# Self-weight products split by node type and moved around the flag sums and the edge counting

### What does this kernel compute?

```python
x = x + _L0_gnn_ref(_layernorm(x), ...)      # the stage that the change touches
# inside _L0_gnn_ref: 625 nodes, 20000 edges, width 512, 3 edge types, 3 node types
xr = jnp.einsum('nd,rde->rne', x, W_rel)                       # products "Y"
msg = xr[edge_type, edge_src] + b_rel[edge_type]
agg = jax.ops.segment_sum(msg, edge_dst, num_segments=N_NODES) # counting matrices times Y
xs = jnp.einsum('nd,tde->tne', x, W_self)                      # products with the self weights
h_self = xs[node_type, jnp.arange(N_NODES)] + b_self[node_type]
return jax.nn.relu(h_self + agg)
# then an expert layer, two graph convolutions and a second expert layer, all untouched
```

### Which lines change?

The 15 self products are taken apart into three groups of five, one for each node type. Type 0 is put ahead of the flag sums, type 1 stays behind them, and type 2 is put behind the closing of the first counting chunk, ahead of the second. VectorE drains each group at the matching place of its own order; the clearing of the zero operand now comes ahead of type 1. ScalarE's conversion of weight unit 7, which had come ahead of the counting, is put behind the second chunk. The amount of arithmetic is the same.

```diff
--- before.py
+++ after.py
@@ -57,7 +57,7 @@
 
 WORK, ACC = {}, {}
 _n = 0
-for _name, _uses in [("T0", 5), ("Y", 15), ("FLAG", 4), ("SELF", 15), ("AGG", 5), ("T1", 5), ("LG", 2), ("T2", 5),
+for _name, _uses in [("T0", 5), ("Y", 15), ("SELF0", 5), ("FLAG", 4), ("SELF1", 5), ("SELF2", 5), ("AGG", 5), ("T1", 5), ("LG", 2), ("T2", 5),
                      ("LGB", 1), ("LI", 2), ("LIB", 1), ("GT", 4), ("FF", 8 * G0 - NT), ("GB", 5), ("T3", 5),
                      ("DEG", 2), ("AG1", 8), ("T4", 5), ("AG2", 8), ("T5", 5), ("LR", 2), ("LRB", 1),
                      ("POS", 1), ("GX", 2), ("END", 0)]:
@@ -79,7 +79,7 @@
     if k < 3:
         return "work", WORK["Y"] + 5 * (k + 1)
     if k < 6:
-        return "work", WORK["SELF"] + 5 * (k - 2)
+        return "work", WORK[f"SELF{k - 3}"] + 5
     if k < 14:
         kind, g = [("h", 0), ("h", 1), ("o", 0), ("h", 2), ("o", 1), ("h", 3), ("o", 2), ("o", 3)][k - 6]
         return ("work", WORK["FF"] + 8 * (g + 1) - NT) if kind == "h" else ("acc", ACC["MOE"] + 5 * (g + 1))
@@ -503,7 +503,7 @@
                     act.wait_ge(work_drained, WORK["Y"] + NT * r + j + 1)
                     copy(Y[:, 0, NT * r + j, :], ytmp[(NT * r + j) % 3], y_hi)
                 hi_unit(r + 2)
-            for t in range(NR):
+            for t in range(2):
                 hi_unit(t + 5)
 
 
@@ -534,6 +534,8 @@
                 for j in range(NT):
                     act.wait_ge(acc_full, NT * c + j + 1)
                     copy(AC[c % 2][:, 0, j, :], ps[j][0:TP, 0:CW], ac_hi)
+                if c == 1:
+                    hi_unit(7)
             norm("x1")
             norm_apply(1, X, U)
             transposed("T1")
@@ -732,15 +734,20 @@
                 weights(r)
                 for j in range(NT):
                     rows_by(work()[0:TP, :], XT, j, r).then_inc(work_full, 1)
+
+            def own(t):
+
+                weights(NR + t)
+                for j in range(NT):
+                    rows_by(work()[0:TP, :], XT, j, NR + t).then_inc(work_full, 1)
+
+            own(0)
             pe.wait_ge(flags_ready, 1)
             for c0, c1 in FLAGS:
                 pe.matmul(work()[:, 0:(c1 - c0) * ET], ones_h[:, :],
                           in_half[:, c0:c1, :].rearrange("p c n -> p (c n)"),
                           start=True, stop=True).then_inc(work_full, 1)
-            for t in range(NR):
-                weights(NR + t)
-                for j in range(NT):
-                    rows_by(work()[0:TP, :], XT, j, NR + t).then_inc(work_full, 1)
+            own(1)
 
             pe.wait_ge(spans_ready, 1)
             pe.wait_ge(zeros_ready, 1)
@@ -779,7 +786,9 @@
                 for j in range(NT):
                     pe.matmul(ps[j][0:TP, 0:CW], zero[:, 0:TP], zero[:, 0:CW],
                               start=False, stop=True).then_inc(acc_full, 1)
-                if c >= 1:
+                if c == 0:
+                    own(2)
+                else:
                     messages(c - 1)
             messages(NT - 1)
 
@@ -1160,6 +1169,18 @@
             self_bias(NR * NT - 1)
             settle()
             dve.nop().then_inc(flags_ready, 1)
+
+            def own(t):
+
+                for j in range(NT):
+                    k = WORK[f"SELF{t}"] + j
+                    dve.wait_ge(work_full, k + 1)
+                    if t >= 1:
+                        dve.wait_ge(work_drained, WORK[f"SELF{t - 1}"] + j + 1)
+                    dve.scalar_tensor_tensor(HB[0:TP, j, :], bank_w(k)[0:TP, :], mask[:, t, j:j + 1],
+                                             HB[0:TP, j, :], ALU.mult, ALU.add).then_inc(work_drained, 1)
+
+            own(0)
             did(dve.scalar_tensor_tensor(ek, etype, float(N), ek, ALU.mult, ALU.add))
             settle()
             did(dve.tensor_scalar(nek, ek, -1.0, None, ALU.mult))
@@ -1200,16 +1221,8 @@
                                   ALU.mult, ALU.add))
             settle()
             dve.tensor_copy(spans[:, :, :], spanf[:, 1:4, :]).then_inc(spans_ready, 1)
-            for n in range(NR * NT):
-                t, j = divmod(n, NT)
-                k = WORK["SELF"] + n
-                dve.wait_ge(work_full, k + 1)
-                if t >= 1:
-                    dve.wait_ge(work_drained, k - NT + 1)
-                dve.scalar_tensor_tensor(HB[0:TP, j, :], bank_w(k)[0:TP, :], mask[:, t, j:j + 1],
-                                         HB[0:TP, j, :], ALU.mult, ALU.add).then_inc(work_drained, 1)
-
             dve.memset(zero, 0.0).then_inc(zeros_ready, 1)
+            own(1)
             dve.wait_ge(spans_ready, 1)
 
             def residual(c):
```

### What does the profiler show before the change?

One profiled execution on the slowest core, in us unless ns is written; L12 is line 12 of the kernel. 1 busy time (PEld: TensorE's weight loads), 2 busy tenths in 40 slices (PEclk: granted clock), 3 DMA queues, 4 the chain that ended last, 5 costly groups with the idle time before them and its releaser, 6 DMA issues.

```text
span 1119.5 us, 16924 instructions
## 1 busy us (share of the span) xinstructions
PE 909.8 (81%) x5505; PEld 791.7 (71%) x5506; DVE 710.5 (63%) x1316; ACT 444.7 (40%) x753; POOL 328.2 (29%) x159
## 2 busy tenths in 40 slices
PE   3969897999778998739588160999999999999980
PEld 2747796888568885539377130998899999989970
DVE  7892587775687676893664870485375585555582
ACT  2221486543213431131120401475365675646660
POOL 4232200000001554220300145254254464443454
PEclk9989898999798997969899555699699999999995
DMA  7221200000495331120200016585466686656554
GB/s 233 72 76 38 76 0 1 1 1 1 170 364 156 102 99 57 37 95 1 94 1 1 0 44 212 194 275 197 154 204 244 208 286 217 225 187 219 181 181 138
DMA packets 48650, 141.02 MB, mean 126 GB/s; under 512 B 7769, under 2 KB 8150, under 8 KB 48350
## 3 DMA queue, kind: packets, MB, share of 16 engines
q1 hardware_dynamic: 38354, 125.17, 32.5%
q10 hardware_dynamic: 5772, 10.12, 2.7%
q0 software_dynamic: 4480, 5.14, 1.7%
HBM read 118.65 MB, written 21.75 MB: 125 GB/s over the span
## 4 chain that ended last, share of the span: by engine, by line
PE 62%; DVE 16%; issue 9%; POOL 5%; DMA 3%; ACT 2%; DVEq 1%; ACTq 0%; POOLq 0%; SPq 0%
PE bank L682 50%; PE bank L773 7%; DVE stats L980 2%; POOL BIG L395 2%; POOL wsp L395 2%; DVE HB L1391 1%; DVE Z L1025 1%; PE bank L700 1%; DVE BIG L973 1%; DMA U<-in_wmoe 1%; DVE HB L1128 1%; POOL BIG L428 1%; PE bank L902 1%; DMA BIG<-og_rows,slot 1%; PE bank L837 1%
## 5 line engine op out<-in xcount | busy, mean ns | idle before, releaser
L682 PE MATMUL bank<-BIG 128*128 128x512 f32 (+5 forms) x1443 | 247.6, 332 | 0.0
L682 PEld LDWEIGHTS bank<-BIG 128*128 128x128 f32 (+2 forms) x1443 | 218.8, 193 | 24.3
L391 POOL TENSOR_TENSOR wsp<-raw,wsp 128x1024 fp32r<-128x1024 f32 x36 | 90.7, 2537 | 443.9 <-ACT wsp L443 443.9
L395 POOL TENSOR_TENSOR wsp<-raw,wsp 128x1024 fp32r<-128x1024 f32 x40 | 96.5, 2415 | 216.7 <-ACT wsp L443 130.5
L682 PE MATMUL bank<-wsp,BIG 128*125 128x512 f32 (+1 forms) x612 | 156.2, 406 | 4.6 <-DVE BIG L973 3.4
L682 PEld LDWEIGHTS bank<-BIG,wsp 128*128 128x128 f32 x1080 | 142.7, 208 | 9.8 <-issue 7.8
L682 PE MATMUL bank<-BIG,wsp 128*128 128x256 f32 (+1 forms) x1080 | 142.9, 296 | 6.9 <-issue 6.9
L443 ACT ACTIVATE wsp<-raw 128x1024 fp32r<-128x1024 f32 x112 | 115.0, 1055 | 76.1 <-PE bank L682 73.9
L682 PEld LDWEIGHTS bank<-wsp,BIG 128*125 128x125 f32 (+1 forms) x612 | 115.1, 192 | 33.1 <-issue 5.3
L682 PE MATMUL bank<-wsp,XT 128*125 128x512 f32 x480 | 116.5, 405 | 5.0 <-issue 3.2
L682 PEld LDWEIGHTS bank<-wsp,XT 128*125 128x125 f32 x480 | 91.7, 192 | 29.3 <-issue 4.2
(11 more groups left out here) (208 smaller groups left out, 1078.7 us busy)
## 6 DMA issues: line engine op xcount, KB each, us to landing
raw<-in_wmoe SPq DMA_DIRECT2D x76, 512.0 KB, 4.5
HB<-in_wmoe SPq DMA_DIRECT2D x38, 512.0 KB, 4.5
U<-in_wmoe SPq DMA_DIRECT2D x38, 512.0 KB, 4.6
raw<-in_wstat SPq DMA_DIRECT2D x36, 512.0 KB, 3.5
xg_rows<-BIG SPq DMA_DIRECT2D x1, 6656.0 KB, 24.1
og_rows<-BIG SPq DMA_DIRECT2D x1, 6144.0 KB, 39.1
Z<-xg_rows SPq DMA_DIRECT2D x10, 512.0 KB, 4.5
BIG<-gate_rows ACTq DMA_DIRECT2D x32, 156.5 KB, 3.2
```

The lines of the kernel that those rows point to most:

```text
L391: pool.tensor_tensor(low, raw[:, slot, :], hi.bitcast(F32), ALU.subtract).then_inc(weight_lo, 1)
L395: pool.tensor_tensor(split_slot(k, 1), raw_slot(k), split_slot(k, 0).bitcast(F32), ALU.subtract).then_inc((even_lo, odd_lo)[k % 2], 1)
L682: last = pe.matmul(o_, l, r, start=start and n == 0 and m == 0, stop=stop and n == len(terms) - 1 and m == 2)
```

### How fast was the old version?

| | before |
|---|---|
| median of 3 executions | 1118.9 us (1113.99 to 1122.57) |
| profiled execution, its own time | 1121.38 us |
| span in the profile | 1119.5 us |
| PE busy / PEld busy | 909.8 us (81%) / 791.7 us (71%) |
| DVE busy | 710.5 us (63%) |
| ACT busy | 444.7 us (40%) |
| POOL busy | 328.2 us (29%) |
| chain that ended last, by engine | PE 62%, DVE 16%, issue 9%, POOL 5%, DMA 3%, ACT 2% |

### What was predicted before the run?

TensorE and VectorE were taken to alternate at being last, with two idle TensorE stretches to fill: 7.2 + 1 + 2.1 + 4 + 1.5 = 15.8 us, less about 1 us, leaving 1104 us, range 1098 to 1111.

### What happened to the run time?

Change in run time: -1.2%.

The kernel after takes 1105.2 us (median of 4 executions, 1100.57 to 1107.99), beside 1116.91 us for the kernel before on the same chip: ratio 0.9879, 95% interval 0.984 to 0.9918. Ratios are worked out from the fast executions alone and are not quotients of the medians, which here would be 0.9895. The forecast was 1104 us, 1098 to 1111. The profiled execution took 1107.99 us, with a span of 1106.1 us instead of 1119.5. The first kernel's median had been 1118.9 us when the forecast was made. Busy times hardly moved: TensorE 908.5 us (909.8 before), VectorE 713.4 (710.5), with the same 16924 instructions.

What follows compares the result with a forecast made beforehand.

Steps and rivals of the forecast that it cites:

- The idle 7.2 us ahead of the flag sums: TensorE's wait before the flag sums, 67.9 to 75.2: type 0 products fill it, gaining 7.2 us.
- The flag sums would take 1 us less: From the flag sums to the first self product: 2.8 us instead of 3.8, with VectorE by then free.
- The first product behind the flag sums: First self product after the flag sums: 2.8 us instead of 4.9 at a clock of 0.59, gaining 2.1 us.
- Type 2 behind chunk 0: Between counting chunks 0 and 1: type 2 covers the accumulators' draining, about 3 us stay behind it, gain 4 us.
- A full clock at the start of chunk 1: Start of counting chunk 1: the clock of 0.63 should then be near full, gaining 1.5 us.
- GpSimd's weight work meeting VectorE's work on the spans: VectorE's spans beside type 1: meeting GpSimd's weight work takes about 1 us off the gain.
- The rival: Later chunks: displaced weight conversions and drains hold VectorE and ScalarE back by more than is gained, about 1125 us; slower: 0.03.

### Why was the prediction right?

The cause of the measured gain is that products which had to be made anyway were moved into two stretches in which TensorE stood idle. The profiled span fell from 1119.5 to 1106.1 us; up to the first transpose behind the edge counting the kernel was 14.7 us ahead, and 1.3 us were given back later. 0.7 us of the 14.7 is an earlier start of that execution.

- **The idle 7.2 us ahead of the flag sums would be filled by the type 0 products.** Right. TensorE ran without a break from the Y products into type 0, and the wait for VectorE's flags is gone. Three work banks were free, and the last two products found theirs drained in time. With type 0 moved alone, the first transpose behind the counting came 11.3 us earlier, 10.6 without that execution's earlier start. That the products must be needed ones was shown by the kernel before with 30 idle products in the same wait: up to that transpose, counted from the end of VectorE's work on Y, it gained 0.8 us.
- **The flag sums would take 1 us less, as VectorE is then free.** The size was right, 2.73 us from the first flag sum to the next self product instead of 3.81, the reason only in part. VectorE still had the last product of type 0 to drain, and TensorE waited 0.42 us for it. What went is that VectorE's step ahead of adding up the sums had taken 2.23 us beside GpSimd's weight work and now took 0.32.
- **The first product behind the flag sums would no longer run at half clock, 2.1 us.** Right in the profile of the kernel after, where 60 matmuls took 14.18 us, with a granted clock of 1.00, but the reason given, the idle time alone, was too narrow, and the term was partly luck. With the wait filled by idle products the clock still fell to 0.50, behind flag sums in which TensorE was busy for 1.02 of 3.80 us. With 30 tiny matmuls put at the start of the kernel after, the same 60 matmuls took 15.70 us, behind flag sums like those of the kernel after (TensorE busy for 1.20 of 2.72 us there, for 1.21 of 2.73 here). The Trainium skill, page "TensorE: Matmul & The Clock Gate", Part 1, says that "the default state is throttled, and activity releases the throttle"; the trace agrees at this place: 0.50 of full speed for the first products behind the 7.2 us of waiting in the kernel before, 1.00 in the products of the kernel after that run without a break, that is 1.2 and 2.4 GHz.
- **Type 2 behind chunk 0 would cover the draining of the accumulators, 4 us.** Right: from the close of chunk 0 to the first counting matmul of chunk 1 the time rose from 7.90 to 17.92 us with 14.1 us of products put in, so 4.1 us are covered. Moved alone, type 2 brought the first transpose forward by 4.2 us; the kernel's total with it (ratio 1.0005, 0.9934 to 1.0077) neither shows nor excludes that.
- **A full clock at the start of chunk 1 would bring 1.5 us.** This step missed. The 100 matmuls took 10.18 us instead of 10.35: 0.2 us. Between the last product and the first counting matmul TensorE was still busy for only 0.93 of 3.10 us, and the clock fell within about a microsecond of the counting's start, to a mean of 0.56 over the next 3.5 us. With ten idle matmuls in that stretch it stayed at 1.00, and the 100 matmuls were done in 9.03 us; but with the 30 tiny matmuls at the start of the kernel after it stayed at 1.00 there too, with nothing put into that stretch, and they took 8.60 us. So the size of the term is borne out, and what decides whether the clock falls there is not shown.
- **GpSimd's weight work meeting VectorE's work on the spans would cost 1 us.** The meeting came and the cost didn't: one span step took 2.77 us instead of 0.55 while GpSimd wrote weight 5, but TensorE had three free banks and went on without a wait. The Trainium skill, page "SBUF — State Buffer", section "SBUF: two separate sides", calls the port pair that VectorE and GpSimd share "an exclusive lock, not a bandwidth split", for a VectorE operation with two inputs in that memory against a GpSimd operation that reads it. The trace agrees: the span step has two such inputs, began at 84.86, and ended at 87.63, behind GpSimd's two operations, which ended at 87.20.
- **The rival, that displaced conversions and drains hold back the later chunks, did not happen.** From the first counting matmul of chunk 1 to the first transpose it took 121.49 us, against 121.65. The first counting chunk took 0.45 us longer.

In sum the steps gave 10.2, 4.1 and 0.2 us, less 0.45 in the first counting chunk, against 10.3, 4 and 1.5 less 1 as forecast. The two steps that missed, 1.3 us too much and 1 us too little, nearly cancelled. That the total came within 1.2 us of the forecast is luck beyond that: by the medians the kernel gained 11.7 us where 14.8 were forecast, and the median of the kernel before had itself moved by 2 us. A stop of TensorE in the second expert layer, with a slow stretch behind it, cost both kernels the same, some 15 us; with 30 tiny matmuls at its start the kernel after was without it and took 1094.43 us, below the forecast's range.

### What carries over to other kernels?

When a chain on another engine leaves TensorE idle, look for products whose operands are ready early and whose results are needed late, and cut them to the size of the hole; what is gained is the hole, as long as free banks let TensorE run ahead of the draining. Count gains of a few microseconds by landmarks in two traces, since an unrelated stage later in the kernel can move the total by more. A refilled wait doesn't of itself keep the clock: with TensorE busy right up to the flag sums, the clock behind them stayed at 1.00 in three kernels, and fell in two, the one with idle products in the wait and the one with tiny matmuls at its start.

### What did the runs show of the hardware that was not expected?

The second expert layer goes through nine items, each of one or two tiles of rows. In the kernel before, the kernel after and both half changes TensorE stopped for 2.5 to 2.7 us, marked "issue", ahead of the third item, where the work first comes back from two tiles to one. Behind the stop TensorE was busy without a break, and yet the granted clock stayed at 0.50 from 790 to 812 us in the kernel before. From the start of the second item's last 36 matmuls (779.13 in that kernel) over the 138 matmuls behind them it took 41.3 to 41.4 us in three of these kernels and 36.9 with type 0 alone moved. With 30 more matmuls in TensorE's program the stop was gone in the traces of all three such kernels, whether the matmuls stood in the wait for the flags or at the start, and the same stretch took 25.9 us. So the stop and the clock behind it cost up to 15.5 us. With 10 more matmuls it was still there, 2.23 us, but the clock came back sooner: 34.8 us.

From the first transpose behind the counting to the end that makes 823.0 to 824.4 us with the stop, 815.4 with it and the earlier clock, 809.1 and 808.1 us without it in the kernel before and 814.4 in the kernel after. The times follow: the 30 tiny matmuls took the kernel before to a ratio of 0.9851 (0.9797 to 0.9905) and the kernel after to 0.975 (0.9701 to 0.980). Single executions also cross over: one of the 18 of the kernel before took 1105.33 us, and one of the four of it with the tiny matmuls 1122.10 us.

The traces also show what the stop coincides with. The profile lists the transfers of instructions by queue (packets, MB, share of the DMA engines), first of the kernel before, then of it with the 30 tiny matmuls:

```profile
q8 instruction: 27, 0.44, 0.2%
```

```profile
q8 instruction: 23, 0.38, 0.1%
```

All five kernels with the stop have 27 packets in this queue, all three without it 23. Between 407 and 606 us of the kernel before one packet of 16 KB comes for about every 250 instructions of TensorE, so the queue is taken to be TensorE's. Its last packet started at 789.05 us in the kernel before and took 1.04 us, and TensorE went on at 790.09; in the other four with the stop the last packet started 1.0 to 1.2 us before TensorE went on. In the three without it no packet came behind 731 us. The stop is therefore a wait for instructions that were brought late, as far as times can show it. Why 30 more matmuls keep those transfers away is open: no kernel was run that moved only the code of these items.
